# Row numbers of the expert tiles loaded 14 tiles ahead instead of 8; biases of the last layers loaded last, in two transfers

## The diff under test

Two things are changed.

The row numbers of the first 14 tiles, not 8, are loaded ahead of the write to `x_mid`, and in the loop those of tile i+14, not i+8, ahead of the write of result i.

The biases `br_f` are loaded by ScalarE not at the start of its prep stream but behind the last piece of `t3`, in two transfers in two steps (slots 16 and 17). Their rounding (`br_h`, `sel_r`) moves to the end of ScalarE's stream, in two steps (slots 22 and 23), and their combination `br_r` to the end of VectorE's (slot 31). VectorE's splits of `wb_raw` come one step earlier by that (slots 9 to 12), and its sums of `t3`, ScalarE's sums of `t12` and TensorE's sum over the partitions later (slots 18 and 19, 18 to 21, and 22), VectorE's thresholds and quantising by one step (slots 22 to 30).

```diff
+IDS_AHEAD = 14
...
-            for i in range(8):
+            for i in range(IDS_AHEAD):
                 load_ids(i)
             sp.wait_ge(o_xs, BATCHES)
             sp.dma_start(xs_b[LAST], v2(xW[LAST % 2], NT)).then_inc(xs_out[LAST % 2], 16)
             for i in range(NTILE):
-                if i + 8 < NTILE:
-                    load_ids(i + 8)
+                if i + IDS_AHEAD < NTILE:
+                    load_ids(i + IDS_AHEAD)
                 sp.wait_ge(m_y, i + 1)
...
                 act.dma_start(cs1[:, :], rope1).then_inc(c_in["b4"], 16)
-                act.dma_start(br_f[:, :], brows).then_inc(c_in["b4"], 16)
...
                 load_t12()
                 yield
-                act.wait_ge(c_in["b4"], 32)
-                ops.activation(br_h[:, :], br_f[:, 0:4 * D], ACT.Copy).then_inc(setup_r, 1)
-                ops.activation(sel_r[:, :], br_f[:, 4 * D:4 * D + P], ACT.Copy).then_inc(setup_r, 1)
                 act.wait_ge(c_in["b1"], 64)
...
                     act.dma_start(t3[:, c], tern3[:, c]).then_inc(c_in["b3"], 16)
                     yield
+                act.dma_start(br_f[:, 0:2 * D], brows[:, 0:2 * D]).then_inc(c_in["b4"], 16)
+                yield
+                act.dma_start(br_f[:, 2 * D:], brows[:, 2 * D:]).then_inc(c_in["b4"], 16)
+                yield
                 act.wait_ge(c_in["b2"], 96)
...
+                act.wait_ge(c_in["b4"], 48)
+                ops.activation(br_h[:, :], br_f[:, 0:4 * D], ACT.Copy).then_inc(setup_r, 1)
+                yield
+                ops.activation(sel_r[:, :], br_f[:, 4 * D:4 * D + P], ACT.Copy).then_inc(setup_r, 1)
+                yield
...
-                dve.wait_ge(setup_r, 2)
-                ops.scalar_tensor_tensor(out=br_r[:, :], in0=br_h[:, :].bitcast(F32), scalar=br_f[:, 4 * D + P:4 * D + P + 1], in1=br_f[:, 0:4 * D],
-                                         op0=ALU.mult, op1=ALU.add).then_inc(bias_r, 1)
-                yield
                 for i in range(4):
                     c = slice(i * 512, (i + 1) * 512)
                     split(wb_raw[:, c], wb_hi[:, c], wb_lo[:, c], q_hi, i + 1, q_lo)
                     yield
-                for _ in range(3):
+                for _ in range(5):
                     yield
...
+                dve.wait_ge(setup_r, 2)
+                ops.scalar_tensor_tensor(out=br_r[:, :], in0=br_h[:, :].bitcast(F32), scalar=br_f[:, 4 * D + P:4 * D + P + 1], in1=br_f[:, 0:4 * D],
+                                         op0=ALU.mult, op1=ALU.add).then_inc(bias_r, 1)
+                yield
...
             def prep():
-                for _ in range(17):
+                for _ in range(19):
                     yield
                 pe.wait_ge(q_abs, 6)
```

## The program it belongs to

```python
x = x + _L0_attn_ref(_layernorm(x), ...)   # 16 heads, 8 key-value heads, rotary positions
x = x + _L0_ffn_ref(_layernorm(x), ...)    # 8 experts of 176 inner channels, the best 2 of a token, and a shared one
x = x + _L1_attn_ref(_layernorm(x), ...)   # linear attention: QKV = X @ W_in.T + b_in; ...; Y @ W_out.T + b_out
x = x + _L1_ffn_ref(_layernorm(x), ...)    # ternary weights: clip(round(w / (mean(abs(w)) + eps)), -1, 1)
```

## Where the time went without the edit

| | us |
|---|---|
| median of three runs | 677.58 |
| the three runs | 679.43, 673.65, 677.58 |
| the profiled execution | 680.99 |
| its span, from the first to the last instruction | 679.2 |

### Its profile

The page is one execution under the profiler, slowest core; times in us unless marked ns, Lnnn a source line. Parts: engine busy times, 40 slices in busy tenths (PEclk is TensorE's granted clock), DMA queues, the critical chain, the costliest instruction groups (busy, mean ns, idle before and its releaser), DMA issues.

```text
span 679.2 us, 10457 instructions
## 1 busy us (share of the span) xinstructions
PE 532.0 (78%) x3558; PEld 429.5 (63%) x3558; DVE 405.4 (60%) x981; ACT 293.4 (43%) x617; POOL 281.9 (42%) x417
## 2 busy tenths in 40 slices
PE   2365978889888888887776498899616899999976
PEld 2243545656556565656465388889615788888875
DVE  2353354767677676756344367697335678888643
ACT  2404436373646455461510046655402355555432
POOL 3705152462726264540303344344167656654210
PEclk9657778999999999997986689999957799999988
DMA  8500001010100101010100067544441111110000
GB/s 302 238 0 17 1 2 32 1 52 12 48 17 17 32 17 33 1 48 2 47 15 17 10 207 196 158 110 115 133 140 53 31 33 40 32 39 17 16 16 31
DMA packets 32787, 39.56 MB, mean 58 GB/s; under 512 B 9792, under 2 KB 27712, under 8 KB 32096
## 3 DMA queue, kind: packets, MB, share of 16 engines
q1 hardware_dynamic: 26016, 25.31, 11.1%
q0 software_dynamic: 4432, 9.33, 5.2%
q10 hardware_dynamic: 2288, 4.26, 2.2%
HBM read 27.25 MB, written 11.51 MB: 57 GB/s over the span
## 4 chain that ended last, share of the span: by engine, by line
PE 56%; DVE 16%; ACT 10%; DMA 7%; issue 4%; POOL 4%; ACTq 1%; SPq 0%; POOLq 0%; DVEq 0%
PE bank_c L1388 5%; PE bank_p L1288 3%; ACT pT L727 3%; PE bank_s L1288 3%; DVE nmx L959 3%; PE bank_s L1419 3%; PE bank_c L1370 3%; PE bank_g L1292 3%; DMA xt<-h_rows,tb_x 3%; PE bank_c L1292 3%; PE bank_c L1294 2%; PE bank_c L1293 2%; PE bank_g L1293 2%; PE bank_g L1294 2%; PE bank_c L1669 2%
## 5 line engine op out<-in xcount | busy, mean ns | idle before, releaser
L727 ACT ACTIVATE pT<-bank_s 128x512 f32<-128x512 f32 x128 | 69.5, 595 | 40.0 <-PE bank_s L1419 39.4
L959 DVE TENSOR_REDUCE nmx<-bank_c 128x2 f32<-128x512 f32 x80 | 55.1, 689 | 43.3 <-PE bank_c L1388 38.3
L493 POOL TENSOR_TENSOR rt<-raw,rope_sb 128x384 f32<-128x384 f32 x16 | 16.1, 1003 | 121.5 <-ACT raw L666 108.2
L594 POOL DMA_INDIRECT xt<-h_rows,tb_x x39 | 38.9, 996 | 60.8 <-DMA tb_x<-row_ids 46.2
L1388 PE MATMUL bank_c<-kT,qT 64*128 64x256 f32 x160 | 44.1, 359 | 25.0 <-DVE nmx L959 20.3
L1388 PEld LDWEIGHTS bank_c<-kT,qT 64*128 64x128 f32 x160 | 26.4, 206 | 50.6 <-DVE nmx L959 37.2
L1419 PE MATMUL bank_s<-qT,kT 64*128 64x512 f32 x128 | 37.7, 519 | 9.8 <-ACT pT L727 5.8
L900 DVE TENSOR_TENSOR mh_lo<-bank_s,mh_hi 128x512 fp32r<-128x512 f32 (+1 forms) x42 | 27.3, 651 | 26.6 <-ACT mh_hi L656 26.4
L603 POOL DMA_INDIRECT yg<-y_rows,row x32 | 31.9, 997 | 21.8 <-DMA y_rows<-yt 13.2
L1370 PE MATMUL bank_c<-pT,vv 128*32 128x256 f32 x512 | 36.4, 404 | 1.3 <-ACT pT L727 1.2
L578 POOL DMA_INDIRECT row_ids<-tok,pos x32 | 31.6, 987 | 9.2 <-issue 8.6
(11 more groups left out here) (303 smaller groups left out, 1777.7 us busy)
## 6 DMA issues: line engine op xcount, KB each, us to landing
y_rows<-yt SPq DMA_DIRECT2D x39, 128.0 KB, 2.4
we_raw<-in_w_e SPq DMA_DIRECT2D x4, 1216.0 KB, 13.8
t<-in_tern ACTq DMA_DIRECT2D x9, 256.0 KB, 3.6
xL<-in_x SPq DMA_DIRECT2D x8, 256.0 KB, 2.9
xW<-in_x SPq DMA_DIRECT2D x8, 256.0 KB, 2.7
h_rows<-hB SPq DMA_DIRECT2D x8, 256.0 KB
x_mid<-xW SPq DMA_DIRECT2D x8, 256.0 KB, 2.1
xB<-x_mid SPq DMA_DIRECT2D x8, 256.0 KB, 4.6
```

The lines of the kernel that those rows point to most:

```text
L594: ops.indirect_dma_start(xt[i % 4][:, :], None, h_d[:, :], bass.IndirectOffsetOnAxis(ap=tb_x[:, i:i + 1], axis=0)).then_inc(m_in[i % 4], 16)
L727: ops.activation(probs(a, h, tc), bS[h], ACT.Exp).then_inc(a_exp, 1)
L959: ops.tensor_reduce(dst, first_bank(u).rearrange("p (st n) -> p st n", st=NT), AX.X, ALU.max, negate=True).then_inc(a_max, 1)
```

## Expected

Row numbers landing late were taken to stall TensorE in slots 8 to 20. -4.30 - 0.30 - 0.51 + 0.55 + 0.20 + 0.10 = -4.26 us, off the median of 677.58, gave 673.3 us, range 669 to 679.5.

## Timing with the edit

The kernel now needs 0.72% less time.

The changed kernel takes 670.92 us in the median of 13 runs (669.03 to 677.36) against 676.94 of the kernel before in 13 runs beside it (673.05 to 685.01). The ratio is 0.9928, 95% interval 0.9902 to 0.9955, or 4.9 us (3.0 to 6.6) less. The changed kernel was timed three times more, on three chips; the ratios there are 0.9901, 0.9959 and 0.9931, so the mean of four is 0.9930. That is faster, by less than 1%.

A forecast was written before the change was run, and what follows sets the result against it.

The forecast's parts named there:

- What bounded the kernel: Slots 8 to 20: late row numbers stall TensorE's xt transposes four times; 14 tiles ahead removes this, -4.30 us.
- The loop: Row numbers 8 ahead: five slots, 10.6 us, must hold two landings, two wake-ups and the queue, and do not.
- SyncE's burst: Six more loads of 1.05 us delay the first result write; lag 1.7 us, room 4.5, price nothing.
- the copies: ScalarE's bias copies leave slot 8, else giving back about 0.9 of 1.33 us; in slots 22 and 23 they cost 0.
- the combination: VectorE's 1.28 us step leaves slot 9, -0.51 us; in slot 31 it costs +0.55, nothing remaining in the next slots.
- The tight slots: Slots 9 to 12: VectorE's splits of wb fill it to about 2.1 us a slot; +0.2 in all, up to 0.8.
- the rival of the stall that moves: Slots 8 to 20: ScalarE and VectorE hold slots at about 2.3 us, losing 2.2 of the gain; about 675.5, chance 0.15.
- The bias issue in slot 3: ScalarE's 0.44 us issue of the bias load ahead of an eviction goes; gain 0 to 0.44, taken 0.3 us.
- Late gathers: Rival: gathers land slower than before; decides from a 7.4 us landing; at 10 us +3.5, about 681; chance 0.07.
- the estimate from the Trainium skill: HBM access up to 2 us at high load: longest landing 7.6 against room of 7.4, 0.6 us for 12 slots.
- That numbers were not late: Rival: row numbers were not what was late and nothing changes, 677.6 us; chance 0.04.
- the rival on the clock: Last phase: one low-clock stretch more or fewer, 3 us either way, 670.4 or 676.2; chance 0.14, half each way.

The follow-up runs named there:

- spread: Changed kernel with lead 12, result writes before number loads, x_mid write last, VectorE's preparation in smaller steps over more slots; ratios to before 0.9920 and 0.9895.
- 14 ahead alone: Kernel before with row numbers loaded 14 tiles ahead, biases loaded, rounded and combined where they were; 676.7 us, ratio 0.9933 to the kernel before.

## Review

### Why the prediction was right

**The time.** 4.3 us less were forecast and 4.9 (3.0 to 6.6) measured; 670.92 lies in the range of 669 to 679.5, 2.4 below the value: the median of before is 0.6 lower in this comparison than the one shown in advance, and the two medians differ by 6.0. Phase M alone is 3.6 us shorter in the mean of the traces (the last result was to be evicted 4.3 us earlier), so that 4.3 and 4.9 lie so close is in part luck. The stages agree more closely. For slots 8 to 20 the sum had 4.30 + 0.51 - 0.20 = 4.61 us less, and the means of the traces give 4.6 (against the first trace of before alone, from which the sum was read, 4.2). For slots 20 to 38 it had 0.55 + 0.10 = 0.65 more, and they give 0.5. That both agree so closely is partly chance, as the points below show: the second holds 0.6 us of ScalarE's sums that came over from the first.

**What bounded the kernel.** This step held. TensorE's waits for `xt` behind slot 1 are gone, slots 8 to 20 take 26.4 to 27.2 us (forecast 26 to 26.7), GpSimd's idle time for numbers fell to 15.3 us (up to 19.3 in the other traces) where 11 was forecast; the waits of slots 8 to 20 name none of it, and where it lies it costs nothing behind the first tile. The buffers set the gathers now, as the prediction said, and the gathers land in time (TensorE waits for none) at 241 GB/s, more than the 220 that it reckoned with.

**The loop.** The prediction listed two landings, two wake-ups and the queue for five slots, and left out the 2.25 us from the transposes to the eviction that opens the next round. The forecast did not suffer, since the stalls were read off TensorE and not worked out from the loop; the expectation for 7 ahead was, and it failed by that.

**SyncE's burst.** It was priced at nothing, with a lag of 1.7 us against a room of 4.5. Measured are 4.3 us of lag and one wait of ScalarE of 0.7 us (0.8 and 0.4 in two other traces, none in the fourth):

```profile
398.10 0.38 ACT L658 ACTIVATE yt<-bank_p 128x256 f32<-128x256 f32 x1 [0.39 <-issue]
...
407.05 0.39 ACT L658 ACTIVATE yt<-bank_p 128x256 f32<-128x256 f32 x1 [0.66 <-DMA y_rows<-yt]
```

So the lag was mis-sized, for a reason that the trace shown in advance does not have: the burst lost 3.7 us in a slow stretch (last section). The price of nothing held all the same. ScalarE is idle for 0.2 to 0.45 us ahead of the evictions around this one too, and slots 8 to 20 are no shorter in the traces that have no such wait (26.67 us with 10 ahead, 26.80 in the fourth of the changed kernel, 26.94 and 27.37 in "spread"). 26 ahead bears the mechanism out. The bound of 4.5 holds only roughly: 4.3 us of lag gave a wait here, and 4.7 gave none with 14 ahead alone.

**The biases.** Leaving the early slots is worth what was said: 0.9 and 0.51 were forecast for the copies and the combination once the stall is gone, and 14 ahead alone loses 1.38, though all in slot 11 and next to nothing in slot 9 (2.20 us). The copies' new place costs nothing, as said: ScalarE makes `br_h` from 439.32 to 440.38 in the changed kernel, while VectorE has thresholds and a quantising step to do until 441.46, and slots 19 to 28 together take 24.0 to 24.2 us with the copies there, 24.1 with 14 ahead alone. The combination's new place was mis-sized, 0.55 against 0.6 to 1.0 (slots 33 to 38, 13.3 to 13.8 us against 12.8 with 14 ahead alone). The step that failed is "The next slots have 0.7 us free each, so nothing remains of it". ScalarE's, VectorE's and TensorE's timelines of the changed kernel, first around the copies, then around the combination:

```profile
439.32 1.06 ACT L829 ACTIVATE br_h<-br_f 128x1024 fp32r<-128x1024 f32 x1
...
441.46 0.68 DVE L907 TENSOR_TENSOR mh_lo<-bank_s,mh_hi 128x512 fp32r<-128x512 f32 x1
...
461.88 1.28 DVE L1201 SCALAR_TENSOR_TENSOR br_r<-br_h,br_f 128x1024 fp32r<-128x1024 f32 x1
463.07 0.68 DVE L907 TENSOR_TENSOR mh_lo<-bank_s,mh_hi 128x512 fp32r<-128x512 f32 x1
...
464.54 0.69 DVE L907 TENSOR_TENSOR mh_lo<-bank_s,mh_hi 128x512 fp32r<-128x512 f32 x1 [0.17 <-ACT mh_hi L658]
...
463.49 0.38 PE L1295 MATMUL bank_s<-ident,xt 128*128 128x128 f32 x2
...
465.99 0.38 PE L1295 MATMUL bank_s<-ident,xt 128*128 128x128 f32 x2
...
468.26 0.38 PE L1295 MATMUL bank_s<-ident,xt 128*128 128x128 f32 x2
...
470.48 0.38 PE L1295 MATMUL bank_s<-ident,xt 128*128 128x128 f32 x2
```

VectorE has caught up by its second split, at 464.54, where it waits for ScalarE again. But TensorE's slots take 2.50, 2.27 and 2.22 us, where 14 ahead alone has 2.13 in each: the slots stay long for some time after the engine that made the delay is free. That the engines hand the delay on to each other is the likely reading; no run was made for it.

**The tight slots.** 0.2 us were taken, up to 0.8. In the first trace slots 11, 14, 15 and 16 take 2.67, 2.71, 2.36 and 2.39 us, the others of the stretch 2.12 to 2.17; in the four traces the stretch is 0.9 to 1.7 us over 12 slots of 2.12. The wait for a write does not show in it (above). So this term lies at its upper bound or a little above, and it is the rival of the stall that moves, in small: the wait that TensorE's matmuls have left there is for VectorE's split. With it the second part of the change comes to nothing, where the sum had 0.6 us for it (0.9 + 0.51 - 0.2 - 0.55 - 0.1), the issue of the bias load apart.

**The bias issue in slot 3.** 0.3 us were taken. No trace can tell: slots 0 to 8 differ by 2 us between two executions of the kernel before.

**The rivals.** Late gathers did not come, and the estimate from the Trainium skill (DMA: Bandwidth & Descriptors, Latency and other measured facts), 0.6 us for landings past their room, is not seen either: TensorE has no such wait. That numbers were not late is refuted by 7, 10 and 14 ahead. The last phase does differ by about the 3 us of the rival on the clock, but by execution and not by the change: phase B of the changed kernel and of the same kernel again,

```profile
482.30:673.30 191.00, 149.83 (x1024) 138.67 (x1024) 119.29 (x288) 74.94 (x161) 94.16 (x152) 0.88 0.15 46
```

```profile
487.60:676.10 188.50, 146.67 (x1024) 135.78 (x1024) 119.24 (x288) 74.89 (x161) 94.52 (x152) 0.91 0.15 47
```

with a mean granted clock of 0.88 and 0.91 and 2.5 us between them, and the two traces of before stand the same way (192.2 us at 0.88 and 188.1 at 0.91). So the sign that the prediction gave, a last phase that changes by more than a us, proves nothing of a change here.

### What to carry to other kernels

Where a loop of transfers runs a fixed number of tiles ahead, add up its whole round, from the event that issues a load to the next such event, and divide by the steps that the lead leaves: 13.0 us over five slots of 2.12 stalled, over seven or eleven it did not. Give it no more lead than that with a margin, as the first burst stands in a queue ahead of other work (26 ahead cost 12 us in slots 8 to 20). An operation moved to slots in which its engine has idle time can still lengthen several slots behind it (0.6 to 1.0 us for one of 1.28); and where two traces of the same code differ by more than the gain, compare stages, and take each kernel's trace twice.

### What was not expected of the hardware

**A stretch in which SyncE is slow.** Its register moves and transfer instructions ahead of 403 us in the first trace of before and in the changed kernel (number, then duration in ns: least, median, most):

```profile
L440 SPq MOVE tb_x<-row_ids x10: 29/29/37, 384.5 to 400.8; - x10
L440 SPq DMA_DIRECT2D tb_x<-row_ids x10: 332/333/373, 384.5 to 400.9; - x10
```

```profile
L442 SPq MOVE tb_x<-row_ids x15: 12/29/701, 381.5 to 402.2; - x15
L442 SPq DMA_DIRECT2D tb_x<-row_ids x15: 13/333/688, 381.5 to 402.2; - x15
```

A move that takes 0.03 us takes 0.70, an issue 0.69 in place of 0.33, and the burst loses 3.7 us (18.36 - 14 x 1.05). It is not of the change: in the second trace of before the burst of 8 takes 12.07 us where the first took 8.36.

```profile
385.59 12.07 SPq L440 DMA_DIRECT2D tb_x<-row_ids  x8
397.68 0.72 SPq L445 DMA_DIRECT2D x_mid<-xW  x1
```

All traces but the first of before have it, with slots 0 to 8 longer by 1.2 to 2.0 us at leads of 8 to 26. What holds the queue there, and whether it is there without the profiler, stays open; no run was made to find it.

**The clock by execution.** Of the 13 executions of the changed kernel, those with the lowest mean granted clock, 0.890, took 674.8, 675.1 and 677.4 us, and those at 0.905 or more 669.0 to 670.9. This spread is larger than the whole effect of the change, which shows in medians and stage by stage.
